# Two moves in the order of a convolution-attention kernel: VectorE's maxima behind statistics and result, TensorE's attention products behind H and the projection

### Which function is being tuned?

```python
# x: (1024, 64, 14, 64) float32
def _gn(v, G=32, eps=1e-5):                  # group norm over (H, W, channels of a group)
    ...
    return ((g - m) / jnp.sqrt(s + eps)).reshape(v.shape)
def _L0_conv_ref(x, w_c, Wq, bq, Wk, bk, Wv, bv, ln_g, ln_b):
    q = jnp.einsum('bcqd,ed->bcqe', x, Wq) + bq
    k = jnp.einsum('bcqd,ed->bcqe', x, Wk) + bk
    v = jnp.einsum('bcqd,ed->bcqe', x, Wv) + bv
    energy = jnp.einsum('bcqd,bckd->bcqk', q, k)
    energy1 = jnp.einsum('al,bclv->bcav', w_c, energy)
    mu = jnp.mean(energy1, axis=-1, keepdims=True)
    var = jnp.mean(jnp.square(energy1 - mu), axis=-1, keepdims=True)
    energy1 = (energy1 - mu) * jax.lax.rsqrt(var + LN_EPS) * ln_g + ln_b
    att = jax.nn.softmax(energy1 / EMB ** 0.5, axis=-1)
    return jnp.einsum('bcal,bclv->bcav', att, v)
x = x + _L0_conv_ref(_gn(x), ...)
```

### What does the change do?

On VectorE, in an even step with statistics left to do, the row maxima of the softmax (`maxima`) come behind `statistics(s, 0)`, `result` and `statistics(s, 1)`, where they stood ahead of all three. On TensorE, `attended(q - Z_LAG)` comes behind the H and output products of its step, where it opened the step. ScalarE, GpSimd and the DMA queues keep their order.

```diff
--- before.py
+++ after.py
@@ -572,7 +572,7 @@
                     denominators(u - 1)
                 if has(q - 1):
                     turn_energies(q - 1)
-                if even and unit(u - 1):
+                if even and unit(u - 1) and not has(s):
                     maxima(u - 1)
                 if not even and unit(u - 1):
                     reciprocals(u - 1)
@@ -583,6 +583,8 @@
                 if has(s):
                     statistics(s, 1)
                 if even:
+                    if unit(u - 1) and has(s):
+                        maxima(u - 1)
                     if unit(u):
                         row_sums(u)
                     if has(s):
@@ -698,8 +700,6 @@
 
             for q in STEPS:
                 u = q // UNIT - 1
-                if has(q - Z_LAG):
-                    attended(q - Z_LAG)
                 if has(q + 1):
                     wait_for_h(q + 1)
                 if has(q - O_LAG):
@@ -710,6 +710,8 @@
                             h_columns(q + 1, b, j)
                         if has(q - O_LAG):
                             outputs(q - O_LAG, b, j)
+                if has(q - Z_LAG):
+                    attended(q - Z_LAG)
                 if q % UNIT == 1 and has(q + 3):
                     group_means(q + 3)
                 if q % UNIT == 0 and unit(u):
```

### What does the profiler show before the change?

One profiled execution on the slowest core, in us unless ns is written; L12 is line 12 of the kernel. 1 busy time (PEld: TensorE's weight loads), 2 busy tenths in 40 slices (PEclk: granted clock), 3 DMA queues, 4 the chain that ended last, 5 costly groups with the idle time before them and its releaser, 6 DMA issues.

```text
span 472.3 us, 18617 instructions; the slowest of 8 cores (460.1 to 472.3 us)
## 1 busy us (share of the span) xinstructions
PE 405.6 (86%) x7560; PEld 264.2 (56%) x7560; DVE 343.7 (73%) x712; ACT 309.2 (65%) x545; POOL 284.7 (60%) x428
## 2 busy tenths in 40 slices
PE   0698789899988999898998889999899999877875
PEld 0344356666654666665665656666666665554442
DVE  7435777686885888887888778888888886665532
ACT  1347667675774878777777677777778876672321
POOL 7415677655776566666566767766656666556600
PEclk9999999898998999999999999999999999999899
DMA  7990226788885888988988879899888866556683
GB/s 220 324 329 5 47 47 179 231 248 277 258 273 178 286 283 254 296 283 255 288 281 246 273 203 309 257 288 282 268 276 276 277 207 199 163 179 207 190 301 135
DMA packets 34021, 110.73 MB, mean 234 GB/s; under 512 B 5136, under 2 KB 5136, under 8 KB 33936
## 3 DMA queue, kind: packets, MB, share of 16 engines
q1 hardware_dynamic: 33792, 109.07, 74.3%
q10 hardware_dynamic: 144, 0.47, 0.4%
HBM read 63.39 MB, written 29.36 MB: 196 GB/s over the span
## 4 chain that ended last, share of the span: by engine, by line
PE 47%; POOL 20%; issue 17%; DVE 8%; ACT 2%; DMA 1%; POOLq 1%; SPq 0%; DVEq 0%; ACTq 0%
PE ps_h L676 14%; PE ps_z L631 12%; PE ps_e L693 8%; PE ps_m L660 7%; POOL att L325 6%; POOL cg L317 4%; DVE res L549 3%; POOL t L347 2%; POOL t L343 2%; PE ps_o L682 2%; DVE cent L516 2%; PE ps_m L651 1%; ACT hbd L378 1%; POOL gscale L302 1%; PE ps_m L643 1%
## 5 line engine op out<-in xcount | busy, mean ns | idle before, releaser
L378 ACT ACTIVATE hbd<-ps_h,h_bias,gscale 64x896 f32<-64x896 f32 x128 | 139.9, 1093 | 52.4 <-PE ps_h L676 50.7
L676 PE MATMUL ps_h<-xt,a_wts 64*64 64x448 f32 x512 | 117.4, 573 | 9.2 <-ACT a_wts L395 5.2
L631 PE MATMUL ps_z<-att_bd,xs 128*64 128x112 f32 x2048 | 117.2, 267 | 9.0 <-issue 7.7
L682 PE MATMUL ps_o<-zt,v_wts 64*64 64x448 f32 x512 | 114.6, 561 | 8.5 <-DVE res L549 8.3
L631 PEld LDWEIGHTS ps_z<-att_bd,xs 128*64 128x64 f32 x2048 | 102.2, 140 | 22.2 <-issue 14.3
L549 DVE SCALAR_TENSOR_TENSOR res<-ps_o,o_bias,xt 128x896 f32<-128x896 f32 x64 | 73.0, 1140 | 31.2 <-PE ps_o L682 31.0
L387 ACT ACTIVATE zt<-ps_z 128x896 f32<-128x896 f32 x64 | 58.7, 917 | 52.1 <-PE ps_z L631 50.6
L693 PE MATMUL ps_e<-hbd,xt 128*28 128x64 f32 x4096 | 75.2, 223 | 15.2 <-issue 13.9
L462 DVE BATCH_NORM_STATS2 stats<-xt 128x6 f32<-128x448 f32 x128 | 76.4, 606 | 1.4 <-DMA xt<-in_x_t 1.4
L317 POOL TENSOR_TENSOR cg<-cent,g_all 128x448 f32<-128x448 f32 x32 | 36.5, 1140 | 65.6 <-DVE cent L516 65.6
L693 PEld LDWEIGHTS ps_e<-hbd,xt 128*28 128x28 f32 x4096 | 62.2, 108 | 19.8 <-issue 18.2
(11 more groups left out here) (59 smaller groups left out, 474.8 us busy)
## 6 DMA issues: line engine op xcount, KB each, us to landing
xs<-in_x_rows SPq DMA_DIRECT2D x64, 512.0 KB, 6.5
xt<-in_x_t SPq DMA_DIRECT2D x64, 448.0 KB, 7.1
out_t<-res SPq DMA_DIRECT2D x64, 448.0 KB, 4.1
att_bd<-att_t SPq DMA_DIRECT2D x128, 128.0 KB, 3.7
const<-in_consts ACTq DMA_DIRECT2D x1, 463.0 KB, 7.1
```

Source lines behind the costliest of these rows:

```text
L378: nc.scalar.activation(hbd[batch(b), q % 2, :, b, 0:ROWS].rearrange("p (y h) w -> p y h w", y=SIDES), ps_h[batch(b), :, 0:HALF].rearrange( ...
L631: z = nc.tensor.matmul(ps_z[other(b), i // (BLOCKS // 2), at:at + 2 * DATA], xs[:, q % XS_SLOTS, b, i], att_bd[:, u % BD_SLOTS, :, q % UNI ...
L676: h = nc.tensor.matmul(ps_h[batch(b), j, 0:HALF], a_wts[batch(b), q % W_SLOTS], columns(q, HALF * j, HALF)[batch(b)], start=True, stop=True)
L682: o = nc.tensor.matmul(ps_o[batch(b), c, 0:HALF], v_wts[other(b), q % W_SLOTS], zt[other(b), q % 2, c], start=True, stop=True)
```

### How long did it take before?

| | before |
|---|---|
| median of 3 runs | 472.73 us (471.78 to 474.56) |
| the profiled execution | 474.12 us; span of its slowest core 472.3 us |
| spans of the 8 cores | 460.1 to 472.3 us, granted clock 0.981 to 0.996 |
| busy: PE / DVE / ACT / POOL | 405.6 (86%) / 343.7 (73%) / 309.2 (65%) / 284.7 us (60%) |
| chain that ended last, by engine | PE 47%, POOL 20%, issue 17%, DVE 8%, ACT 2% |
| ACT idle before `zt`, before `hbd` | 52.1 us (PE ps_z 50.6), 52.4 us (PE ps_h 50.7) |
| one `res` / one `stats` / one `tmax` on DVE | 1140 / 606 / 616 ns |

### What was predicted before the run?

The prediction took a ring through TensorE and ScalarE's fixed copy order to bound the loop. 472.7 us before, plus 45 us for 28 units and 6 us for the last eight steps, gave 524 us, range 507 to 540.

### Did it help?

Run time went up by 27.0%.

The kernel after takes 601.12 us (median of 4 runs, 600.09 to 602.22) against 473.64 us for the kernel before, measured beside it: a ratio of 1.270, 95% interval 1.265 to 1.2755. The prediction was slower, at 524 us within 507 to 540; the direction held and the size did not.

A forecast was written before the change was run, and what follows sets the result against it.

The forecast's parts named there:

- the ring: Main loop: H, z products, zt, hbd, a_wts, next H wait on each other; 14.5 us per unit against 12.9.
- 26 x 1.6: Main loop: each unit of two steps with both H and z was to take 1.6 us more, 14.5 against 12.9.
- 2 x 1.6 + 6: End of program: 1.6 us more per unit, and some 6 us more in the last eight steps.
- the prediction's 28: Main loop: the 56 steps with both H and z, as 28 units, 28 x 1.6 = 45 us more.
- 0.1 us to release TensorE: Main loop, before the next H: about 0.1 us to release TensorE, added after a_wts.
- steps of 7.0 and 7.5 us: Main loop: 7.0 us in an odd step, 7.5 us in an even one, which includes the exponential of about 0.5 us.
- the last eight steps: End of program: output products wait for zt directly instead of running beside it, some 6 us more.
- late maxima cost little: VectorE, even steps: maxima come about 2 us later, yet the exponential stands behind hbd, which is later still.

The follow-up runs named there:

- swapped with early maxima: Kernel after with hbd ahead of zt on ScalarE and the maxima back at their old place on VectorE: 506.07 us, ratio 1.058.

### Why was the prediction wrong: the ring was there, but longer, and TensorE's clock fell in it?

The main cause: TensorE's z products (attention times the rows of x) were moved behind H (x times the folded weights), while ScalarE still copies z out (`zt`) ahead of H (`hbd`). One ring of H, z products, `zt`, `hbd`, the scaled weights and the next H then paces the loop, and TensorE idles so long in it that its clock falls. With the late products alone the kernel took 601.24 us, as with the whole change (601.12). With ScalarE's two copies swapped it took 499.38 us. With TensorE's idle time filled by products that nobody reads it took 562.59 us.

The profiles' spans, 472.3 us before and 599.2 us after, differ by 126.9 us. The first maxima start at 44.7 us in both, and their starts divide the rest (DVE, the 29th maxima of before, of after and of the kernel with filled holes):

```profile
404.83 0.62 DVE L527 TENSOR_REDUCE tmax<-t 128x32 f32<-128x448 f32 x1 [0.54 <-POOL t L347]
```

```profile
506.31 0.62 DVE L527 TENSOR_REDUCE tmax<-t 128x32 f32<-128x448 f32 x1 [0.52 <-POOL t L347]
```

```profile
467.62 0.62 DVE L527 TENSOR_REDUCE tmax<-t 128x32 f32<-128x448 f32 x1 [0.54 <-POOL t L347]
```

| | before | after | holes filled | cost of the change | predicted |
|---|---|---|---|---|---|
| 28 units, first to 29th maxima | 360.1 | 461.6 | 423.7 | 101.5 | 26 x 1.6 = 42 |
| of that: ring at full clock | | | | 423.7 - 360.1 = 63.6 | 42 |
| of that: half clock | | | | 461.6 - 423.7 = 37.9 | 0 |
| from there to the end | 67.5 | 92.9 | 91.6 | 25.4 | 2 x 1.6 + 6 = 9 |
| sum | | | | 126.9 | 51 |

The first two of the 28 units have no z yet and take 24.5 us before and after. So 26 of them carry the ring, and the two others of the prediction's 28 lie behind the 29th maxima. In the kernel with filled holes the first two take 26.1 us; counted from the third maxima, the two shares of the cost are 62 and 39 us.

- **The ring, right as a mechanism.** The prediction said that `hbd` would stand behind `zt`, which waits for z products made after H, and that this ring exceeds a step. The chain after shows it, ScalarE's share of the chain rose from 2% to 25%, and swapping the two copies took about 100 us off. The Trainium skill says of the queues, in "TensorE: Matmul & The Clock Gate", section "Architectural detail: the array is 16× 32×32, not 1× 128×128", that ScalarE's and VectorE's are strictly first in, first out. The trace agrees: while TensorE makes z, 1.71 us in an odd step, H lies finished in PSUM and ScalarE waits ahead of `zt`, where it idles 243.0 us in all.
- **The ring, too short by 0.9 us a unit.** The prediction closed it with `a_wts` and 0.1 us to release TensorE, a figure that no row showed, and so had steps of 7.0 and 7.5 us. At full clock they take 7.45 and 7.92 us. Missing was `v_wts`, behind `a_wts` on ScalarE, which the output products between H's products need (0.25 us in the chain), and the release took 0.35 us. Over the 26 units that is 23 us, which is the step from 42 to 63.6 us within 1 us.
- **The clock, left out altogether.** This is the largest single miss, 38 us. The prediction had no term for it: it took each product at its duration in the busy kernel. In the kernel after TensorE idles 2.4 us at the end of odd steps, and in the next H and z its granted clock is 0.54 to 0.64: these z products take 2.65 us instead of 1.71, and in the middle of the run this recurs nearly every unit. With the holes filled the clock there is 1.00, its mean goes from 0.905 to about 0.98, and the unit from 17.0 to 15.4 us. The same page of the Trainium skill, section "HAM oscillation — how this bites in real kernels", tells of a loop whose products run cold again after each wait for a transfer. The trace agrees in the pattern, with a wait for ScalarE of 2.4 us in place of the transfer.
- **The end of the program, 25 us instead of 9.** The prediction counted two more units of the ring there and, for the last eight steps, only the wait of the output products for `zt`. The two units take 19.0 and 21.6 us where they took 13.6 and 13.1, at a mean clock of 0.75 where it was 1.00: 14 us instead of 3. From there on it is 52.3 us instead of 40.8: 11 us instead of 6. What the two units had beyond the ring: no statistics are left in them, and VectorE's `res` is the last thing of an even step, behind the square sums, which wait for the mixing. Mixing now stands behind the z products, and the next output products wait for `res`. VectorE in the kernel after (start, us, engine, operation, idle before):

```profile
535.51 0.62 DVE L510 TENSOR_REDUCE esum<-ps_m 128x32 f32<-128x448 f32 x1 [9.62 <-PE ps_m L662]
...
538.17 0.62 DVE L523 TENSOR_REDUCE ssum<-sq 128x32 f32<-128x448 f32 x1 [1.39 <-ACT sq L414]
538.71 1.14 DVE L549 SCALAR_TENSOR_TENSOR res<-ps_o,o_bias,xt 128x896 f32<-128x896 f32 x1
```

  It idles 9.62 us before the row sums, and `res` ends at 539.85; the next output products start at 540.00. This chain was read from the trace and not tried apart. With ScalarE's copies swapped the stretch from the 29th maxima to the end still takes 85.5 us, and with the late maxima alone 67.1, as before. So 18 of the 25 us come with the late z products in whichever order ScalarE takes them.
- **The maxima, right here and wrong as a rule.** The prediction said that late maxima cost little. In the whole change they do: with them put back the time stayed at 601.24 us. Alone, in the kernel before, they cost 4.3% (496.87 us): TensorE's stops inside its products rose from 10 to 23 us a core to 24 to 34 us, and its busy time by some 8 us with the lower clock behind them. Nearly all of these stops end 1.2 to 1.7 us after a packet of TensorE's own instructions has landed, so they are most likely waits for instructions. In the kernel after such stops are at most 1.1 us a core; that the long waits for ScalarE hide them is argued and not tried. Why the maxima bring the stops is open.

### What carries over to other kernels?

When a product moves behind another on the producing engine, look at the order in which the consuming engine takes the two results: two in-order queues that disagree turn two overlapped stages into one ring, and swapping two lines there was worth 100 us. Close such a ring with everything that the next product waits for, not only with the operand of its own line, and follow the move into the last steps, where the other engines' order is another. Where a change makes TensorE idle some microseconds in every round, price its products at the lower clock too. And an engine move that is harmless beside another one need not be harmless alone.

### What did the runs show of the hardware?

- The granted clock fell after a pause of 2.4 us in each unit, and not after one of 1.3 us in the same unit. It fell not at once, but 0.8 us after TensorE had restarted. Adding 34 products per unit that nobody reads raised TensorE's busy time from 446.2 to 465.9 us and lowered the kernel's from 601.12 to 562.59 us.
- In this kernel TensorE stopped for 3.8 us between two products of one series with no semaphore outstanding. The stop seen closely fell into a stretch with 332 GB/s on the DMA engines and was followed by some 8 us at reduced clock (0.76, 0.50, 0.55).
- TensorE's program came in packets of 16 KB on a queue of its own: 60 for 15120 matmuls and weight loads, 75 with 3808 more. In five kernels (before, late maxima alone, after, ScalarE swapped, swapped with early maxima) 184 stops of TensorE of more than 1 us had no releaser in the profile, and 183 of them ended 1.2 to 1.7 us after such a packet had landed. What delays a packet was not tried.
